# A graph layer's adjacency turned by transposing transfers in fp8 pairs

**Profile.** How to read it: one execution, slowest core, us unless ns; L and a number is a source line. 1 busy time by engine, 2 the same in 40 slices (tenths; PEclk the granted TensorE clock), 3 DMA queues, 4 the chain that set the end, 5 groups by cost and what they waited for, 6 DMA issues and landing times.

```text
span 802.8 us, 21823 instructions
## 1 busy us (share of the span) xinstructions
PE 654.0 (81%) x8727; PEld 578.1 (72%) x8727; DVE 621.9 (77%) x1602; ACT 473.4 (59%) x565; POOL 386.4 (48%) x379
## 2 busy tenths in 40 slices
PE   0478887889779889869889789569997997998993
PEld 0366776667567668658668667458997997998993
DVE  6646887787878998868898987698659768867873
ACT  4889888689878999978889889533102002002001
POOL 4006777776677676777666776653004004004000
PEclk9999999799989999989999999879999999999997
DMA  9744756654755665755574752751024014000001
GB/s 323 235 157 167 281 187 216 239 214 175 266 193 198 249 227 188 267 192 198 208 269 177 275 209 67 280 211 50 1 69 169 1 33 187 19 2 1 27 1 29
DMA packets 36819, 129.53 MB, mean 161 GB/s; under 512 B 6752, under 2 KB 19296, under 8 KB 32624
## 3 DMA queue, kind: packets, MB, share of 16 engines
q1 hardware_dynamic: 22288, 104.99, 35.0%
q0 software_dynamic: 10272, 21.06, 8.2%
q10 hardware_dynamic: 4160, 2.10, 0.9%
HBM read 107.09 MB, written 21.04 MB: 160 GB/s over the span
## 4 chain that ended last, share of the span: by engine, by line
PE 32%; DVE 19%; issue 19%; POOL 16%; DMA 5%; ACT 4%; POOLq 2%; DVEq 2%; ACTq 0%; SPq 0%
POOL G L389 16%; PE psB L806 11%; PE psA L806 11%; DVE weights L1150 6%; DVE acc L933 5%; DMA G<-h_rows,idx 5%; PE psB L698 4%; DVE acc L1001 3%; PE psA L669 1%; POOLq L404 1%; PE psA L659 1%; ACT arena L425 1%; PE psB L681 1%; ACT r_all L452 1%; PE psB L686 1%
## 5 line engine op out<-in xcount | busy, mean ns | idle before, releaser
L389 POOL DMA_INDIRECT G<-h_rows,idx x321 | 349.8, 1090 | 185.1 <-issue 184.2
L698 PE MATMUL psB<-h,arena 128*128 128x128 bf16 x3072 | 223.1, 224 | 73.0 <-DVE acc L933 71.1
L698 PEld LDWEIGHTS psB<-h,arena 128*128 128x128 fp8e4 x3072 | 188.5, 101 | 112.5 <-DVE acc L933 93.0
L1150 DVE SCALAR_TENSOR_TENSOR weights<-r_all,lam,arena 128x1024 f32<-128x1024 f32 x128 | 178.8, 1429 | 38.3 <-PE psA L806 20.1
L933 DVE TENSOR_TENSOR acc<-acc,psB 128x512 f32<-128x512 f32 x224 | 154.1, 688 | 26.2 <-PE psB L698 10.4
L438 ACT ACTIVATE arena<-psA 128x1024 fp8e4<-128x1024 f32 x128 | 131.0, 1024 | 33.3 <-PE psA L669 32.8
L432 ACT ACTIVATE arena<-psA 128x1024 fp8e4<-128x1024 bf16 x128 | 130.1, 1024 | 29.5 <-PE psA L659 28.3
L806 PE MATMUL psA<-Whg,weights 128*128 128x129 f32 x1024 | 119.2, 278 | 10.8 <-DVE weights L1150 10.8
L806 PEld LDWEIGHTS psA<-Whg,weights 128*128 128x128 f32 x1024 | 117.7, 195 | 12.6 <-issue 10.7
L1001 DVE TENSOR_TENSOR acc<-acc,G 128x512 f32<-128x512 f32 x128 | 89.1, 696 | 48.4 <-SPq L286 39.0
L806 PE MATMUL psB<-Whg,weights 128*128 128x129 f32 x1024 | 115.9, 275 | 8.3 <-DVE weights L1150 8.3
(11 more groups left out here) (137 smaller groups left out, 545.4 us busy)
## 6 DMA issues: line engine op xcount, KB each, us to landing
arena<-in_adj SPq DMA_DIRECT2D x32, 2048.0 KB
maskT_rows<-arena SPq DMA_DIRECT2D x32, 512.0 KB
arena<-maskT_rows SPq DMA_DIRECT2D x4, 4096.0 KB, 14.2
G<-h_rows,idx POOLq DMA_INDIRECT x321
x_sb<-in_x SPq DMA_DIRECT2D x4, 512.0 KB, 6.0
h_rows<-r_all ACTq DMA_DIRECT2D x4, 512.0 KB, 5.9
out<-h SPq DMA_DIRECT2D x3, 512.0 KB, 3.2
out<-h SPq DMA_DIRECT2D x2, 256.0 KB, 2.3
```

What stands on the lines that cost most here:

```text
L389: pool.indirect_dma_start(G[:, b, k, :], None, h_ext, bass.IndirectOffsetOnAxis(ap=idx[:, b, k:k + 1], axis=0), bounds_check=N + P - 1, oo ...
L698: last = pe.matmul(p_G[c % 2][:, s * P:(s + 1) * P], first[:, t % 2, j, :], h3[:, j, part, :], start=part == 0, stop=part == 2)
L1150: V.scalar_tensor_tensor(weights[:, n % WB, :].rearrange("p (i r) -> p i r", i=SB), r_all[:, SP_ROWS * s:SP_ROWS * (s + 1)].rearrange("p ( ...
```

**Starting point.**

- time, median of 3 runs: 810.45 us (808.0 to 811.34)
- the profiled execution's own time: 804.54 us
- its span: 802.8 us
- granted TensorE clock, mean: 0.962
- busy: TensorE, VectorE, ScalarE, GpSimd: 654.0, 621.9, 473.4, 386.4 us
- ScalarE, copies of transposed signs (L432), 32 tiles: 130.1 us
- TensorE, transposes of signs (L659), 32 tiles: 83.5 us
- ScalarE, signs (L425), 32 tiles: 115.7 us
- ScalarE busy from 600 to 650 us (phase two): 5.29 us
- transfer engines' busy share, 252 to 348 us: 0.63

**Computes.**

```python
h = relu(layernorm(x))
x = x + where(any(adj[i] != 0), max over j with adj[i, j] != 0 of h[j], 0)
h = relu(layernorm(x))
Wh = h @ W
e = leaky_relu(Wh @ a[:D] + (Wh @ a[D:]).T, 0.2)
attention = softmax(where(adj > 0, e, -9e15), axis=1)
x = x + elu(attention @ Wh)
```

**Modification.** ScalarE writes the signs straight as fp8, interleaved so that the two bytes of a pair are the entries u and u + 2048 of a row. A transposing transfer, issued by SyncE, moves these pairs as two-byte elements, so that the mask arrives turned, with the blocks j and j + 16 interleaved; readers of the mask use a stride of two. SyncE waits for the transfer (`turned`) before it stores the mask. TensorE's transposes, ScalarE's copies and their PSUM buffers go; `find_first` gets two PSUM buffers. The mask keeps negative signs, so the test for them moves: ScalarE reads each stored tile in phase two and sums relu of the negated signs (`find_below`).

```diff
@@ -43,7 +43,8 @@
     GB = 4
     NB = T // GB
     FIELDS = P // BITS
-    KW = FIELDS + 2
+    KW = FIELDS + 1
+    TC = T // 2
     KEYS = T * KW
     SB = 8
     NS = T // SB
@@ -67,7 +68,7 @@

         h_ext = nc.dram_tensor("h_rows", [N + P, D], F32, kind="Internal").ap()
         h_rows = h_ext[0:N]
-        maskT_rows = nc.dram_tensor("maskT_rows", [T, P, T, P], FP8, kind="Internal").ap()
+        maskT_rows = nc.dram_tensor("maskT_rows", [T, P, TC, P, 2], FP8, kind="Internal").ap()

@@ -83,10 +84,13 @@
         weights = sb("weights", [P, WB, SP_ROWS])

         adj_t = arena[:, 0:2 * N].bitcast(I32).rearrange("p (b j) -> p b j", b=2)
-        sign = arena[:, 2 * N:3 * N].bitcast(BF16).rearrange("p (b j) -> p b j", b=2)
-        maskT = arena[:, 3 * N:3 * N + N // 2].bitcast(FP8).rearrange("p (b s i) -> p b s i", b=2, s=T)
+
+        sign = arena[:, 2 * N:2 * N + N // 2].bitcast(FP8).rearrange("p (b u h) -> p b u h", b=2, h=2)
+        maskT = arena[:, 3 * N:3 * N + N // 2].bitcast(FP8).rearrange("p (b c i h) -> p b c i h", b=2, c=TC, h=2)
         first = arena[:, 3 * N + N // 2:4 * N].bitcast(FP8).rearrange("p (b s i) -> p b s i", b=2, s=T)
-        M = arena[:].bitcast(FP8).rearrange("p (b i s r) -> p b i s r", b=2, i=SB, s=T)
+        sign_pairs = arena[:, 2 * N:2 * N + N // 2].bitcast(BF16).rearrange("p (b u) -> p b u", b=2)
+        mask_pairs = arena[:, 3 * N:3 * N + N // 2].bitcast(BF16).rearrange("p (b c i) -> p b c i", b=2, c=TC)
+        M = arena[:].bitcast(FP8).rearrange("p (b i c r h) -> p b i c r h", b=2, i=SB, c=TC, h=2)
         h_sb = r_all[:].rearrange("p (t d) -> p t d", t=T)
         left = weights[:, 0, :].rearrange("p (t d) -> p t d", t=XT)
         elu = h3[:].rearrange("p t k d -> p (t k d)").bitcast(F32)[:, 0:6 * SP_ROWS]\
...
@@ -286,19 +290,23 @@
                 sp.sem_inc(rows_landed, 1)

             def load_masks(s):
-                sp.dma_start(M[:, s % 2].rearrange("p i s r -> p i (s r)"), mask_blocks[s]).then_inc(M_in[s % 2], 16)
+                sp.dma_start(M[:, s % 2].rearrange("p i c r h -> p i (c r h)"), mask_blocks[s]).then_inc(M_in[s % 2], 16)

             for t in range(T):
+                b = t % 2
+                sp.wait_ge(sign_ready, t + 1)
+                if t >= 2:
+                    sp.wait_ge(mask_stored[b], 16 * (t // 2))
+                    sp.wait_ge(key_ready, t - 1)
+                sp.dma_start_transpose(mask_pairs[:, b], sign_pairs[:, b]).then_inc(turned[b], 16)
                 if t + 2 < T:
-                    sp.wait_ge(sign_ready, t + 1)
-                    sp.dma_start(adj_t[:, t % 2], adj_tiles[t + 2]).then_inc(adj_in[t % 2], 16)
+                    sp.dma_start(adj_t[:, b], adj_tiles[t + 2]).then_inc(adj_in[b], 16)
+                sp.wait_ge(turned[b], 16 * (t // 2 + 1))
+                sp.dma_start(maskT_rows[t], maskT[:, b]).then_inc(mask_stored[b], 16)
                 if t == T - 1:
                     for b in range(2):
                         sp.wait_ge(mask_stored[b], 16 * (T // 2 - 1))
-                    sp.wait_ge(sign_ready, T)
                     load_masks(0)
-                sp.wait_ge(T_copied, CT * (t + 1))
-                sp.dma_start(maskT_rows[t], maskT[:, t % 2]).then_inc(mask_stored[t % 2], 16)
                 if t >= 2:
                     tell_landed(t - 2)

@@ -311,6 +319,7 @@
             for s in range(NS - 1):
                 if s + 2 < NS:
                     sp.wait_ge(w_ready, T * (s + 1))
+                    sp.wait_ge(below_known, SB * (s + 1))
                     load_masks(s + 2)
                 sp.wait_ge(out_ready, s + 1)
                 sp.dma_start(out_blocks[s], elu[:, s % 2, 2]).then_inc(out_stored[s % 2], 16)
...
@@ -421,21 +430,15 @@
             def take_sign(t):
                 act.wait_ge(adj_in[t % 2], 16 * (t // 2 + 1))
                 if t >= 2:
-                    act.wait_ge(T_ready, CT * (t - 1))
-                act.activation(sign[:, t % 2], adj_t[:, t % 2], ACT.Sign, accum_out=sign_sum[:, t:t + 1]).then_inc(sign_ready, 1)
-
-            def take_T(t, k):
-                if k == 0 and t >= 2:
-                    act.wait_ge(mask_stored[t % 2], 16 * (t // 2))
-                    act.wait_ge(key_ready, t - 1)
-                act.wait_ge(T_ready, CT * t + k + 1)
-                act.activation(maskT[:, t % 2, k * TS:(k + 1) * TS, :], p_T[k % 2], ACT.Relu, saturate=False).then_inc(T_copied, 1)
+                    act.wait_ge(turned[t % 2], 16 * (t // 2))
+                act.activation(sign[:, t % 2].rearrange("p u h -> p h u"), adj_t[:, t % 2].rearrange("p (h u) -> p h u", h=2),
+                               ACT.Sign, saturate=False).then_inc(sign_ready, 1)

             def take_Q(t, k):
                 if k == 0 and t >= 2:
                     act.wait_ge(first_ready, NB * (t - 1))
                 act.wait_ge(Q_ready, CT * t + k + 1)
-                act.activation(first[:, t % 2, k * TS:(k + 1) * TS, :], p_Q, ACT.Relu, saturate=False).then_inc(Q_copied, 1)
+                act.activation(first[:, t % 2, k * TS:(k + 1) * TS, :], p_Q[k % 2], ACT.Relu, saturate=False).then_inc(Q_copied, 1)

             def zero(t):
                 if t >= 2:
...
@@ -545,24 +542,20 @@
                 g, q = t // GR, t % GR
                 more = t + 1 < T
                 if more:
-                    take_T(t + 1, 0)
-                    take_T(t + 1, 1)
                     take_Q(t + 1, 0)
                 if q == 1 and g >= 2:
                     copy_s(g - 2)
                 if q == 2 and g >= 2:
                     copy_Wh(g - 2)
-                if more:
-                    take_T(t + 1, 2)
-                    take_Q(t + 1, 1)
                 if q == 0 and g >= 2:
                     norm(g - 2)
                 if t + 2 < T:
                     take_sign(t + 2)
+                if more:
+                    take_Q(t + 1, 1)
                 if q == 1 and g >= 2:
                     copy_t(g - 2)
                 if more:
-                    take_T(t + 1, 3)
                     take_Q(t + 1, 2)
                 if q == 2 and g >= 1:
                     root(g - 1)
@@ -595,8 +588,18 @@
                 return act.activation(elu[:, s % 2, 1, i, :], att[s % 2][:, i // 2, i % 2 * D1:i % 2 * D1 + D], ACT.Relu,
                                       scale=rden[:, SB * s + i:SB * s + i + 1])

+
+            def find_below(s):
+                act.wait_ge(M_in[s % 2], 16 * (s // 2 + 1))
+                for i in range(SB):
+                    if s or i:
+                        act.wait_ge(below_known, SB * s + i)
+                    act.activation(below[:], M[:, s % 2, i].rearrange("p c r h -> p (c r h)"), ACT.Relu, scale=-1.0, saturate=False,
+                                   accum_out=below_sum[:, SB * s + i:SB * s + i + 1]).then_inc(below_known, 1)
+
             for s in range(NS - 1):
                 b = s % 2
+                find_below(s)
                 act.wait_ge(divisor_ready, s + 1)
                 if s >= 2:
                     act.wait_ge(out_ready, s - 1)
...
@@ -648,25 +652,18 @@

         @block.tensor
         def _(pe):
-            def turn_signs(t, k):
+            def mask_of(t, j, n=1):
+
+                return maskT[:, t % 2, j % TC:j % TC + n, :, j // TC]
+
+            def find_first(t, k):
                 n = CT * t + k
                 if k == 0:
-                    pe.wait_ge(sign_ready, t + 1)
+                    pe.wait_ge(turned[t % 2], 16 * (t // 2 + 1))
                 if n >= 2:
-                    pe.wait_ge(T_copied, n - 1)
-                for s in range(TS):
-                    j = k * TS + s
-                    last = pe.transpose(p_T[k % 2][:, s * P:(s + 1) * P], sign[:, t % 2, j * P:(j + 1) * P], ident_b[:])
-                last.then_inc(T_ready, 1)
-
-            def find_first(t, k):
-                n = CT * t + k
-                pe.wait_ge(T_copied, n + 1)
-                if n:
-                    pe.wait_ge(Q_copied, n)
+                    pe.wait_ge(Q_copied, n - 1)
                 for h in range(2):
-                    j = k * TS + h * GB
-                    last = pe.matmul(p_Q[:, h * 512:(h + 1) * 512], prefix_b[:], maskT[:, t % 2, j:j + GB, :], start=True, stop=True)
+                    last = pe.matmul(p_Q[k % 2][:, h * 512:(h + 1) * 512], prefix_b[:], mask_of(t, k * TS + h * GB, GB), start=True, stop=True)
                 last.then_inc(Q_ready, 1)

             def keys_of(j):
@@ -678,7 +675,7 @@
                         pe.wait_ge(slots_known, t)
                     pe.matmul(p_key[:, 0:KEYS], ident_b[:], group_b[:], start=True, stop=False, skip_group_check=True)
                 for j in range(k * TS, (k + 1) * TS):
-                    pe.matmul(keys_of(j), maskT[:, t % 2, j, :], pack_b[:, 0, :], start=False, stop=False, skip_group_check=True)
```

(62 more changed lines are left out.)

**Outcome.** Slower: a run takes 12.5% more time than it did.

The changed kernel takes 912.01 us (median; 905.18 to 915.16) against 809.23 us (806.54 to 811.34) for the kernel before beside it: a ratio of 1.125, 95% interval 1.120 to 1.131. It is slower by 102.8 us. The profiled execution's span is 913.3 us, where before's was 802.8.

The account below looks back on a forecast made before the run. Phase one's two-tile gather loop was the bound: 6 us transfer plus 1 us products less 1.5 us savings, 5.5 us per two tiles; after slack 2.1 a tile, times 31, 65 us on 810: 875 us, range 835 to 950.

Parts of the forecast that it names:

- The mechanism: Phase one: SyncE issues tile t's transposing transfer only after telling that tile t-3's rows landed; TensorE waits; 65 us more.
- a loop over two tiles: Phase one: 13.3 us from landing to published list, about 15 us of gathering, with handshake slack 30.5 us for two tiles.
- the removed work of TensorE and ScalarE: Phase one: 32 transposes (2.6 us) and four copies (4.1 us) leave each tile, without setting the loop.
- the transfer takes 6 us: Phase one: estimate for the transposing transfer, from plain 512 KB transfers of 3.2 to 6.0 us; added to every two-tile loop.
- 1 us of products: Phase one: TensorE's products behind the transfer add 1 us to every two-tile loop.
- earlier copies give back 1 to 1.5 us: Phase one: earlier copies may shorten VectorE's 13.3 us from landing to published list by 1 to 1.5 us.
- slack takes part of the rest: Phase one: existing slack absorbs part of at most 2.7 us a tile, leaving 2.1 us a tile.
- the test for negative entries is free: Phase two: some 29 us more of ScalarE per stage, where it is busy 5 us in 50, off the path.
- The other side: Phase one: transfer lands in under 3 us while GpSimd and VectorE still wait for earlier lists; then about 795 us.
- The rival: Theory B of the later-telling run: transfer traffic, pairs or strided mask reading cost time wherever issued; above 870 us; no chance given.

**Why the prediction was right.**

The mechanism was forecast and is what the runs show; the time was put 37 us too low, inside the range.

The main cause, with its number: SyncE, which runs its program in order, issues the transposing transfer of tile t only after it has seen the gathered rows of tile t-3 land, and TensorE cannot go on without that transfer. Fifteen times in phase one, once in two tiles, the transfer lies in the chain of waits, 89.5 us in all. When SyncE tells of a landing one tile later, and nothing else is changed, the kernel takes 838.4 us in place of 912.0; with the adjacency load then put back behind the landing, 821.5. So 73.6 us of the 102.8 are the order's, and 90.5 us order and the load's place together.

Point by point:

- That phase one is a loop over two tiles, closed by the gathers' landing: right, though VectorE's wait for a landing, given as up to 4.03 us, reaches 5.3. The transfer appears in the chain once in two tiles. VectorE's maxima over gathered rows, 128 in each kernel, run from 77.5 to 553.5 us before and from 73.7 to 661.3 us after: 476.0 and 587.6 us, 3.6 us more a tile.
- That the removed work of TensorE and ScalarE (2.6 and 4.1 us a tile) doesn't set that loop: right. From VectorE's first use of TensorE's products after a landing to the published list it took 11.46 us in the mean before and takes 11.13 after.
- That the transfer takes 6 us, estimated from plain transfers of the same size: right. The 15 in the chain have a mean of 6.0 us with their issue.
- That 1 us of products stands behind it: too small. In the turn whose rows land at 266.1 us it is 2.3 us from the transfer's end to VectorE's first use (272.93 to 275.28), 1.0 for the two first-neighbour products and 1.3 for the rest.
- That earlier copies give back 1 to 1.5 us, and that slack takes part of the rest, so that 2.1 us a tile, 4.2 in two, remain: this is the term that was mis-sized. Measured over the 15 turns after and 12 landings before, VectorE's first use of TensorE's products comes 9.2 us behind the landing instead of 1.2, so transfer and products add 8.0 us where 7 were reckoned. The rest of the way gives back 0.3 us, not 1.5. From landing to published list that is 20.4 us instead of 12.7, or 7.7 more in two tiles, where 5.5 were reckoned. Of these 7.2 were measured in two tiles (3.6 a tile), so slack took about 0.5 us and not 1.3. The three differences, 1.0, 1.2 and 0.8 us, are the step from 4.2 to 7.2.
- Part of the loss may lie with the clock, which the prediction left out and no run isolated. The granted clock of TensorE was 0.95 from 100 to 400 us before and 0.81 after, where TensorE stood idle up to 16.6 us at a time. In the turn that starts at 266.1 us two first-neighbour products took 1.03 us right after the wait and 0.60 us later (mean of one over the whole kernel 395 ns before, 459 after). By these two figures this pair alone cost about 6 us more over the 15 turns, an estimate.
- That the test for negative entries is free: right within 3 us. ScalarE was busy 49.3 us of the 50 from 708 to 758 us, and phase two took 250.9 us where it took 248.0.
- The other side, in which the transfer lands in under 3 us while others are late: it didn't happen. No transfer took less than 4.3 us from the start of its issue.

The rival, that the transfer's traffic and the strided mask cost the time wherever they stand, falls as the main cause: a kernel with the transfers, the strides and phase two's test all in place took 821.5 us. Put the other way round, the kernel before with no transposing transfer at all, but with its copies made to wait for the same landing, went from 808.0 to 857.4 us in one run. A smaller part of the rival stays. With both remedies 12.5 us remain above the kernel before (95% interval of the ratio 1.009 to 1.023), about one of them in phase two, and in phase one the chain shows transfers of 6.4 to 14.3 us among other traffic, in a loop of one tile with ScalarE's sign. That loop also sets a limit to the first remedy: with the later telling and each transfer made twice the kernel took 904.4 us, 66.0 more than with the later telling alone.

**What to carry to other kernels.**

A queue that issues transfers in program order is an engine on the path like any other: look at which wait stands ahead of each new transfer in its program, and who needs the result. Work taken off two busy engines brings nothing if what replaces it starts later than they did; here the replaced work ran ahead of a landing and its replacement behind it. And a transfer's place decides what it collides with: moving the telling freed the transposing transfer, but took a 2 MB load along into the gathers' last rows.

**What the hardware showed.**

A transposing transfer of 512 KB within on-chip memory took 4.3 us at least, 5.7 us as the median and 6.8 us at most, from the start of its issue to SyncE's next step behind the wait for it, over the 32 of the changed kernel. Of that the issue held SyncE's queue for 1.8 to 3.0 us; the issue of the plain store behind it, of the same size, held it 0.33 us. It is also costly in engine time. SyncE's queue moved 16.79 MB more than before in 66,560 packets more, about 252 bytes each. Its share rose from 35.0% of 802.8 us to 42.9% of 913.3 us, which is 110.8 us more of all 16 engines, 3.5 us a transfer, or about 150 GB/s. With each transfer made twice the share was 49.2% of 984.5 us: another 92.6 us, 2.9 us a transfer, or about 180 GB/s. The same queue's traffic before moved 104.99 MB in 281.0 us, 374 GB/s. The shares include what the packets waited for each other.

With the 2 MB load issued ahead of it the same transfer took 6.4 to 14.3 us in the chain of waits, and its issue held the queue for 1.8 to 8.0 us. In the kernel that only told of landings later the last 64 KB of a gather took 4.5 to 8.0 us there, with such a load issued 3.3 to 9.6 us ahead in eleven of twelve cases. In the kernel before, with the load 11.6 to 16.9 us ahead, they took 2.4 to 3.0 us in eleven of twelve.

The packets' size agrees with the Trainium skill, "DMA: Bandwidth & Descriptors", section "SDMA does more than copy", which gives the transposing path a tile of 256 bytes. The Trainium skill, "Advanced Engine Details and Errata", section "X-Bar Transpose (TRN2)", says that transposing transfers are as fast as regular ones and puts them at 350 to 400 GB/s. This case measured 150 to 180 GB/s by engine time for pairs turned from on-chip to on-chip memory, about half of that or less, and the measurement decides here.
